# Edges from a node to itself in a slot of their own: one contiguous load in place of one gather per block

## The diff under test

The edges whose source equals their destination get a class of their own above the 8 others (their type is raised by 504 while they are sorted), and each is put at slot 0 of its block, at the place of its destination; the other edges are sorted into slots 1 to 34. The rows of slot 0 are then 128 consecutive rows of the table, which SyncE loads with one transfer into a buffer of two entries. GpSimd skips slot 0. Slot 0 can hold every type, so its relation product covers all four pairs of classes. The ring has 17 entries in place of 18. A count of nodes with two such edges is added to what sends the layer to the serial loop.

```diff
--- before.py
+++ after.py
@@ -31,7 +31,7 @@
 NP = 125
 PER = E // NP
 GROUPS = PER // GRAN
-RG = 18
+RG = 17
 
 
 
@@ -80,6 +80,7 @@
 PAIRS = BINS - 1
 PT = 2 * BIN
 TO_BIN = -(-(1 << 16) // BIN)
+LOOP = BINS * BIN
 HT = H // P
 HG = 30
 HN = PER // HG
@@ -100,18 +101,20 @@
 
 def turns(b):
 
-    n = (P if b < NB - 1 else TAIL) * E / N
+    n = (P if b < NB - 1 else TAIL) * (E - N) / N
     out = []
     for j in range(1, BINS):
         f = j * BIN / R
         spread = 4 * sqrt(n * f * (1 - f) + n * f * f)
-        out.append((max(int((n * f - spread) // P), 0), min(ceil((n * f + spread) / P), C)))
+        out.append((max(int((P + n * f - spread) // P), 1), min(ceil((P + n * f + spread) / P), C)))
     return out
 
 
 def pairs(b, k):
 
-    first = [0] + [lo for lo, hi in turns(b)]
+    if k == 0:
+        return list(range(0, BINS, 2))
+    first = [1] + [lo for lo, hi in turns(b)]
     end = [hi for lo, hi in turns(b)] + [C]
     has = [c for c in range(BINS) if first[c] <= k < end[c]]
     odd = len(has) % 2 and has[-1] == PAIRS
@@ -265,8 +268,10 @@
         o += RW + 1
         types_h = arena[:, o:o + P].bitcast(F16).rearrange("p (r e) -> p r e", r=2)
         o += P
-        turn_at = arena[:, o:o + PAIRS * NB].rearrange("p (b c) -> p b c", c=PAIRS)
-        o += PAIRS * NB + 1
+        turn_at = arena[:, o:o + BINS * NB].rearrange("p (b c) -> p b c", c=BINS)
+        o += BINS * NB
+        twice = arena[:, o:o + NB]
+        o += NB + 1
         keyed_lo = arena[:, o:o + TAKE * WINS].bitcast(F16).rearrange("p (h q c w) -> p h q c w", h=2, c=TAKE, w=FOUR)
         o += TAKE * WINS
         keyed_hi = arena[:, o:o + TAKE * WINS].bitcast(F16).rearrange("p (h q c w) -> p h q c w", h=2, c=TAKE, w=FOUR)
@@ -297,7 +302,7 @@
         o += RB * (C + 1)
         load3 = Xf[:, o:o + 3 * RB * (C + 1)].bitcast(F16).rearrange("p (r j b k) -> p r j b k", r=2, j=3, k=C + 1)
         o += 3 * RB * (C + 1)
-        early = Xf[:, o:o + PAIRS * NB].rearrange("p (b c) -> p b c", c=PAIRS)
+        early = Xf[:, o:o + BINS * NB].rearrange("p (b c) -> p b c", c=BINS)
         to_q = Xf[:, o:o + TC4 * P // 2].bitcast(F16).rearrange("p (g q t) -> p g q t", q=P, t=TWO)
         o += TC4 * P // 2
         to_s = Xf[:, o:o + TC4 * C // 2].bitcast(F16).rearrange("p (g s t) -> p g s t", s=C, t=TWO)
@@ -363,6 +368,8 @@
 
 
         o = RG * W + SG * P + ROOM * P
+        own_rows = work[:, o:o + 2 * W].rearrange("p (r w) -> p r w", w=W)
+        o += 2 * W
         f1 = work[:, o:o + 2 * H].rearrange("p (t n) -> p t n", t=2)
         o += 2 * H
         f2 = work[:, o:o + HT * D].rearrange("p (t n) -> p t n", t=HT)
@@ -404,6 +411,7 @@
         mv = sb("mv", [P, 4])
         moved_by = sb("moved_by", [P, 2])
         eps = sb("eps", [P, 1])
+        lone = sb("lone", [P, 1])
         ssq = sb("ssq", [P, NB])
         b128 = sb("b128", [P, NB])
         starts = sb("starts", [P, NB + 1])
@@ -582,7 +590,18 @@
         def loads(n):
 
             k = n % RG
-            return n // RG + 1 + (len(range(k, C * FETCHED, RG1)) if k < RG1 else 0)
+            return len([m for m in range(k, n + 1, RG) if m % C]) + (len(range(k, C * FETCHED, RG1)) if k < RG1 else 0)
+
+        def rows_of(n):
+
+            return gath[:, n % RG, 0:DW] if n % C else own_rows[:, n // C % 2, 0:DW]
+
+        def landed(n):
+
+            h, i = n // C % 2, n // C // 2
+            if n % C:
+                return s_g[n % RG], 16 * loads(n)
+            return s_wl[h], 16 * (2 * WINS * len(range(h, COUNTED, 2)) + i + 1)
 
         def summed(n):
 
@@ -795,12 +814,22 @@
             sp.wait_ge(s_split, PAIRS)
             unordered(1)
 
+            def load_own(b):
+
+                if b >= 2:
+                    sp.wait_ge(s_mm, summed(C * (b - 2) + MM))
+                sp.dma_start(own_rows[:, b % 2, :], t2_d[P * b:P * b + P, :]).then_inc(s_wl[b % 2], 16)
+
+            load_own(0)
             load_old1(0)
             load_types(0)
             load_types(1)
+            load_own(1)
             for n in range(2, NB * SPB):
                 if n % SPB == SPB - 1 and n // SPB + 1 < NB:
                     load_old1(n // SPB + 1)
+                    if n // SPB + 2 < NB:
+                        load_own(n // SPB + 2)
                 load_types(n)
 
             for c in range(NB // 7):
@@ -833,6 +862,8 @@
 
             def gathers():
                 for n in range(SLOTS):
+                    if n % C == 0:
+                        continue
                     if n >= RG:
                         pool.wait_ge(s_mm, summed(n - RG + 1))
                     pool.indirect_dma_start(gath[:, n % RG, :], None, t2_d, bass.IndirectOffsetOnAxis(
@@ -960,7 +991,7 @@
                 if k % SG == 0:
                     pe.wait_ge(s_sel, FETCHED * C // SG1 + n // SG + 1)
                 pe.wait_ge(s_po, n + 1)
-                ins = nc.tensor.matmul(psE[:, b % 2, 0:DW], sel[:, n // SG % 3, k % SG, :], gath[:, n % RG, 0:DW],
+                ins = nc.tensor.matmul(psE[:, b % 2, 0:DW], sel[:, n // SG % 3, k % SG, :], rows_of(n),
                                        start=False, stop=(k == C - 1))
                 if n % MM == MM - 1 or n == SLOTS - 1:
                     ins.then_inc(s_mm, 1)
@@ -1048,6 +1079,11 @@
                                            start=(k == 0), stop=(k == C - 1))
                 ins.then_inc(s_sm, 1)
 
+            def loops_total():
+
+                pe.wait_ge(s_rk, RANKS + 1)
+                nc.tensor.matmul(psT[:, 0, BINS * C:BINS * C + 1], ones[:, :], need[:, :], start=True, stop=True).then_inc(s_rp, 1)
+
             def first_pass():
                 turn_window(0)
                 for i in range(RB):
@@ -1056,6 +1092,8 @@
                 for t in range(STEPS + 54 + PAIR):
                     b, w = t // WINS, t % WINS
                     i, k = t // PAIR, t % PAIR
+                    if t == STEPS + 1:
+                        loops_total()
                     if i < COUNTED and k % 2 == 0:
                         histogram(t // 2)
                     if 1 <= i <= COUNTED and k >= 2:
@@ -1740,7 +1778,8 @@
                     v.tensor_copy(wt[:, :, :, :].rearrange("p m t i -> p m (t i)"), psE[:, 0:3, :]).then_inc(s_wc, 1)
 
                     dve.wait_ge(s_edges, 16 * 3 * NB)
-                    v.tensor_copy(typ[:, 0:SLOTS], typi)
+                    link(v.tensor_tensor(typ[:, 0:SLOTS], srci[:, :], dsti, ALU.is_equal))
+                    v.scalar_tensor_tensor(typ[:, 0:SLOTS], typ[:, 0:SLOTS], float(LOOP), typi, ALU.mult, ALU.add)
                     q = RP
                     for k in range(4):
                         link(v.tensor_tensor(gates[0:q, 0, :].rearrange("p (b c) -> p b c", b=4),
@@ -1856,8 +1895,8 @@
             def products(n):
 
                 dve.wait_ge(s_rel, n + 1)
-                dve.wait_ge(s_g[n % RG], 16 * loads(n))
-                rows = gath[:, n % RG, 0:DW]
+                dve.wait_ge(*landed(n))
+                rows = rows_of(n)
                 v.tensor_tensor(rows, rows, psR[n % BANKS][:, 0:DW], ALU.mult).then_inc(s_po, 1)
 
             def parts(c):
@@ -1885,9 +1924,9 @@
                 link(v.tensor_scalar(src_a[:, 0:w], t, float(TO_BIN), None, ALU.mult))
                 link(v.tensor_scalar(src_a[:, 0:w], src_a[:, 0:w], 16, None, ALU.logical_shift_right))
                 link(v.tensor_copy(cc, src_a[:, 0:w]))
-                link(v.scalar_tensor_tensor(cc, ok, float(BINS), cc, ALU.mult, ALU.add))
+                link(v.scalar_tensor_tensor(cc, ok, float(2 * BINS), cc, ALU.mult, ALU.add))
                 for c in range(BINS):
-                    ins = v.tensor_scalar(marked[:, 0:nb, c, :], cc.rearrange("p (b k) -> p b k", k=C), float(BINS + c), None,
+                    ins = v.tensor_scalar(marked[:, 0:nb, c, :], cc.rearrange("p (b k) -> p b k", k=C), float(2 * BINS + c), None,
                                           ALU.is_equal)
                 ins.then_inc(s_rk, 1)
 
@@ -1910,10 +1949,10 @@
 
                 m = BINS * C
                 dve.wait_ge(s_rp, 2 * b + 1)
-                link(v.tensor_tensor_scan(before[:, 1:m + 1], ones[:, 0:1].broadcast_to([P, m]), psT[:, 0, 0:m], 0.0,
+                link(v.tensor_tensor_scan(before[:, 1:m + 1], ones[:, 0:1].broadcast_to([P, m]), psT[:, 0, 0:m], float(P),
                                           ALU.mult, ALU.add))
                 dve.sem_inc(s_pl, 1)
-                link(v.tensor_copy(turn_at[:, b, :], before[:, C:m].rearrange("p (c k) -> p c k", k=C)[:, :, 0]))
+                link(v.tensor_copy(turn_at[:, b, :], before[:, 1:m + 1].rearrange("p (c k) -> p c k", k=C)[:, :, C - 1]))
 
             def places(r, i):
 
@@ -1926,12 +1965,14 @@
                 dve.sem_inc(s_pl, 1)
                 link(v.tensor_tensor(flat, flat, mine, ALU.mult))
                 link(v.tensor_reduce(spot[:, first:first + C], flat.rearrange("p (c k) -> p k c", k=C), AX, ALU.add))
```

(27 more changed lines are left out.)

## What the kernel has to compute

```python
src = concatenate([_s, _d, _loop]); dst = concatenate([_d, _s, _loop])   # _loop = arange(6250)
order = argsort(dst, stable=True); src, dst = src[order], dst[order]
edge_type = randint(0, 500, (206250,))
...
m = linear(h[src] * relation_emb[edge_type]) * gate(relation_emb[edge_type])
m = m * max(deg_src[src] * deg_dst[dst], 1) ** -0.5
h_agg = segment_sum(m, dst, 6250)          # rows of 256 floats
h_out = linear(h + h_agg)
```

## The kernel as it stood

| | before |
|---|---|
| time, median of 3 (lowest to highest) | 4660.82 us (4640.81 to 4667.41) |
| profiled execution: time, span | 4634.56 us, 4632.5 us |
| PE busy (share), instructions | 3611.5 us (78%), 23540 |
| DVE busy (share), instructions | 2778.0 us (60%), 9160 |
| POOL busy (share), instructions | 2610.0 us (56%), 2573 |
| DMA bytes moved, mean rate | 541.99 MB, 117 GB/s |
| chain that ended last | PE 51%; DVE 24%; another core or an unknown queue 12%; issue 9% |

### Its profile

How to read it: one execution, slowest core, us unless ns; L and a number is a source line. 1 busy time by engine, 2 the same in 40 slices (tenths; PEclk the granted TensorE clock), 3 DMA queues, 4 the chain that set the end, 5 groups by cost and what they waited for, 6 DMA issues and landing times.

```text
span 4632.5 us, 70768 instructions
## 1 busy us (share of the span) xinstructions
PE 3611.5 (78%) x23540; PEld 2787.4 (60%) x23540; DVE 2778.0 (60%) x9160; ACT 936.5 (20%) x2408; POOL 2610.0 (56%) x2573
## 2 busy tenths in 40 slices
PE   7738888888888885777788777877877877788775
PEld 6716666676676663555666555655655655566554
DVE  8988888888888863444444444444444444444445
ACT  4042333333333331001111111111111111111111
POOL 1006676776766663665665565655655655565650
PEclk9559999999999997888888898888988988898897
DMA  6144555555555555444443344433434444443442
GB/s 176 19 156 118 136 141 138 139 142 136 141 137 139 138 139 159 109 107 103 107 110 103 104 108 109 109 106 103 111 103 106 112 103 105 105 114 101 108 108 69
DMA packets 281768, 541.99 MB, mean 117 GB/s; under 512 B 78816, under 2 KB 185456, under 8 KB 281412
## 3 DMA queue, kind: packets, MB, share of 16 engines
q0 software_dynamic: 136080, 394.05, 32.7%
q1 hardware_dynamic: 125796, 126.41, 9.5%
q10 hardware_dynamic: 19536, 17.02, 1.2%
HBM read 492.60 MB, written 44.66 MB: 116 GB/s over the span
## 4 chain that ended last, share of the span: by engine, by line
PE 51%; DVE 24%; another core or an unknown queue 12%; issue 9%; ACT 2%; DMA 1%; POOL 0%; DVEq 0%; SPq 0%; ACTq 0%
PE psE L963 15%; PE psY L948 6%; PE psT L948 6%; PE psE L1220 3%; PE psE L1003 3%; PE psE L1239 3%; DVE arena L1800 3%; DVE relw L1825 2%; PE psE L1018 2%; DVE arena L1718 2%; PE psY L926 2%; DVE X L1839 2%; DVE X L1953 2%; DVE arena L1861 2%
## 5 line engine op out<-in xcount | busy, mean ns | idle before, releaser
L838 POOL DMA_INDIRECT arena<-t_d,srci x1715 | 1631.3, 951 | 1156.7 <-issue 568.4
L963 PE MATMUL psE<-arena 128*128 128x257 f32 x3430 | 1159.9, 422 | 490.2 <-DVE arena L1861 271.8
L891 POOL DMA_INDIRECT X<-t1b_d,srci x840 | 966.5, 1151 | 765.0 <-DMA t1b_d<-arena 270.2
L963 PEld LDWEIGHTS psE<-arena 128*128 128x128 f32 x3430 | 579.1, 207 | 613.8 <-issue 290.3
L1861 DVE TENSOR_TENSOR arena<-arena,psY 128x257 f32<-128x257 f32 x857 | 342.1, 419 | 734.7 <-remote 260.8
L1861 DVE TENSOR_TENSOR arena<-arena,psT 128x257 f32<-128x257 f32 x858 | 342.2, 419 | 714.5 <-remote 266.2
L1003 PE MATMUL psE<-arena,X 128*128 128x256 bf16 (+1 forms) x3675 | 563.7, 284 | 24.2 <-issue 23.4
L948 PE MATMUL psT<-relw,arena 126*128 126x257 bf16 x2574 | 464.4, 291 | 21.4 <-DVE arena L1852 13.2
L948 PE MATMUL psY<-relw,arena 126*128 126x257 bf16 x2577 | 461.7, 290 | 6.2 <-issue 6.0
L1018 PE MATMUL psE<-X 128*128 128x256 bf16 (+1 forms) x2520 | 415.5, 280 | 30.2 <-issue 11.7
L1003 PEld LDWEIGHTS psE<-arena,X 128*128 128x128 bf16 x3675 | 358.9, 102 | 98.6 <-issue 34.5
(11 more groups left out here) (346 smaller groups left out, 4482.7 us busy)
## 6 DMA issues: line engine op xcount, KB each, us to landing
arena<-types_d SPq DMA_DIRECT2D x245, 220.5 KB
arena<-t_d,srci POOLq DMA_INDIRECT x1715
X<-t1b_d,srci POOLq DMA_INDIRECT x840
arena<-acc_d SPq DMA_DIRECT2D x98, 130.0 KB
t1b_d<-arena SPq DMA_DIRECT2D x7, 1347.5 KB, 6.4
arena<-dst_p SPq DMA_DIRECT2D x400, 1.5 KB
arena<-src_p SPq DMA_DIRECT2D x400, 1.5 KB
acc_d<-arena ACTq DMA_DIRECT2D x1, 6370.0 KB, 22.5
```

The lines of the kernel that those rows point to most:

```text
L838: pool.indirect_dma_start(gath[:, n % RG, :], None, t2_d, bass.IndirectOffsetOnAxis(ap=srci[:, n:n + 1], axis=0)).then_inc(s_g[n % RG], 16)
L891: pool.indirect_dma_start(ring1[:, n % RG1, :], None, t1b_d, bass.IndirectOffsetOnAxis(ap=srci[:, at:at + 1], axis=0)).then_inc(s_g[n % RG ...
L963: ins = nc.tensor.matmul(psE[:, b % 2, 0:DW], sel[:, n // SG % 3, k % SG, :], gath[:, n % RG, 0:DW], start=False, stop=(k == C - 1))
```

## On the chip

| | before | after |
|---|---|---|
| time, median of 10 (lowest to highest) | 4651.5 us (4629.28 to 4667.41) | 47043.35 us (47023.42 to 47067.36) |
| profiled execution, span | 4632.5 us | 47052.4 us |
| instructions | 70768 | 146168 |
| DMA bytes, mean rate | 541.99 MB, 117 GB/s | 1517.53 MB, 32 GB/s |

A forecast was written before the change was run, and what follows sets the result against it. No engine was taken as full; a ring of gathered rows couples them in the second aggregation. Terms of -31 us (gathers), +37 (class pairs), +42 (ring) and +10 (first pass) sum to +58 us: 4,720 us, range 4,610 to 4,810.

The forecast's parts named there:

- the serial loop: Unordered loop of 1,650 serial steps, entered if a node has two edges to itself; many times the present time, chance 0.2.
- the ordered path: The layer run without the unordered loop of 1,650 serial steps; forecast +58 us, 4,720 us.
- the outcome given 0.62: Whole kernel slower than before, chance 0.62, with the 0.2 for the unordered loop inside it; faster 0.22, within 0.5% 0.16.
- One gather less per block: Second aggregation: one gather a block removed, 1.25 us, 61 us in all; half counted on the path, -31 us.
- The ring of 17 entries: Second aggregation: ring cut from 18 entries, one idle during slot 0; GpSimd waits longer for TensorE, +42 us.
- The half slot: Growth assumed in one of GpSimd's waits for TensorE per block: 0.85 us a block, +42 us.
- The entry that idles while slot 0 passes: One of the 17 ring entries, idle during slot 0; counted within the ring's +42 us.
- Four class pairs at slot 0: Slot 0's relation product takes four pairs for one: 49 us in all, three quarters on the path, +37 us.
- The sorting: First pass: some 50 short VectorE operations more, below 0.29 us each, about +10 us.
- the strongest way to a faster end: GpSimd's issue sets every catch-up's pace: all 61 us come off, extra matmuls fall into TensorE's waits; 4,610 us.

## Looking back

### Why the prediction was wrong

It forecast 4,720 us by the ordered path and set the serial loop apart as a condition with a chance of 0.2. The condition decided everything. That is the step that failed: the guard was read rightly, as a node with two edges to itself that sends the whole layer through 1,650 serial steps, but whether the input meets it was left as a chance, and a small one, although the prediction itself said that random pairs would be expected to give some such nodes. The reference answers it without any profile: 100,000 pairs are drawn with both ends from 6,250 nodes, so about 100,000 / 6,250 = 16 pairs have equal ends, and the chance that none has is e to the power of -16, about one in nine million. Each such pair brings two more edges from that node to itself beside its own loop. The input has 17 such nodes. The change puts the edge from a node to itself at one fixed place of slot 0, so a node with three of them can't be held there, and the guard fires.

That the kernel came out slower, the outcome given 0.62, is luck for most of that chance: 0.42 of it stood for an ordered path that turned out faster.

- **The main cause.** With 17 subtracted from the count of such nodes, and all else of the change in place, the kernel took 4514.05 us where the kernel before took 4579.62 us on the same chip. A kernel with the count left out of the conditions (and with three of slot 0's four class pairs taken away) did not run the loop either, at 4515.55 us. So the count, 17, is alone what sends the layer to the loop; the bounds on the slots, which the change also shifts, hold. In the changed kernel's trace the loop's steps take 25.7 us each, and 1,650 of them are about 42,400 us; the two kernels differ by 42,392 us (47043.35 less 4651.5).
- **Why a step is so long.** It is a chain of transfers. Of the 26.8 us of one step in the trace, 12.5 us go to the scatter to memory, 2.9 us to the load of 125 edges and 4.0 us to the gather of their relation rows, beside about 2 us of multiplying, summing and adding and some 5 us mostly of issuing. The prediction called the loop many times the present time and gave no number; it was ten times. The Trainium skill, "DMA: Bandwidth & Descriptors", in the section "Anatomy of one DMA — SWDGE (gpsimd) path", says that a transfer's fixed cost is mostly the wait for its completion, and that this wait can be surprisingly long when the target is HBM. The trace agrees in direction: the gathers of the loop into on-chip memory land in 3.9 to 4.2 us by the median, the scatter of as many rows to memory in 11.2 us. No run here tells completion from other causes of that difference, such as rows written more than once in a scatter: the edges are sorted by destination and a node has 33 of them on average (206,250 over 6,250), so 125 edges write the same few rows again and again.
- **One gather less per block: half on the path, 31 us.** Too small. The 49 gathers taken away cost 61 us of GpSimd's time, and the prediction counted half, as the chain alternates between TensorE and late rows. With the contiguous load put in place of slot 0's gather and no other change of the work, the kernel took 4516.86 us, against 4568.84 us with the same ring and all gathers: 52 us less. Most of the gathers' time came off, not half. GpSimd issued as many gathers in the same time as before, and TensorE summed more slots beside them; why the gathers keep that number while GpSimd still waits for TensorE was not isolated.
- **The ring of 17 entries: 42 us more.** Wrong. Cutting the ring alone from 18 to 17 entries gave 4568.84 us beside 4579.62 us, a ratio of 0.9982 with an interval that holds 1. GpSimd's waits for TensorE had been read as a cost of the ring's length; they were there with either length (439 us in 2,500 us with 17 entries, 416 us with 18) and their sum did not tell what one entry is worth. The half slot that the term added to a wait was also taken a little long: 1.71 us a slot spreads the start and the end of the pass over its slots, while in the 2,500 us of the trace before it is 1.59 us (1569 gathers). The entry that idles while slot 0 passes is part of the run with the load, and so inside its 52 us.
- **Four class pairs at slot 0: 37 us more.** Wrong. With three of them taken away the time stayed, 4515.55 us against 4514.05 us. The 441 extra matmuls did take TensorE's time (its relation matmuls were busy 962 us with them and 925 us without); that three quarters of their price would be on the path was the error.
- **The sorting: 10 us more.** With the contiguous load alone the kernel took 4516.86 us, with the sorting and the four pairs as well 4514.05 us: no cost that shows.
- **The sum.** The ordered path was forecast at 58 us more than before and measured at 66 us less (4579.62 to 4514.05), so it had the wrong sign even without the loop. The case that the prediction named as the strongest way to a faster end, all gathers off and the matmuls hidden, is near what the ordered path did.

### What to carry to other kernels

A guard that sends rare inputs to a slow path has to be priced like any other term: the share of inputs that meet it times the cost of the path. Read first from the reference whether the input at hand meets it; random data brings coincidences, and their expected number is one division. On a ring that couples engines, the wait for a free entry is no proof that the ring is short: here an entry fewer cost nothing, and a gather fewer per block gave most of its own duration back.

### What the runs showed of the hardware

- The scatter of 125 rows to memory took 11.2 us by the median from issue to landing, nearly three times the 3.9 us of the gather of the same 125 rows from the same memory array. Both repeat the few destination rows of the step, so repeated rows alone don't make a transfer long; whether writing them does is open.

```profile
arena<-t_d,arena POOLq DMA_INDIRECT x1650, 3.9
arena<-relw_d,arena POOLq DMA_INDIRECT x1650, 4.2
arena<-acc_d,arena POOLq DMA_INDIRECT x1650, 3.9
acc_d<-arena POOLq DMA_INDIRECT x1650, 11.2
```

- The granted TensorE clock was 0.50 throughout the loop, its lower level of 1.2 GHz, while TensorE did one product of two matmuls about every 26 us, and 0.86 on average again in the 3,052 us that hold the second pass.
